# More heads projected at a stretch's entry, and the context's loads asked for in parts from the group before, in a decoder layer with a delta-rule scan

### What is the reference?

```
h = layernorm(x)
q, k, v = silu(conv4(h @ Wq)), silu(conv4(h @ Wk)) * DK**-0.5, silu(conv4(h @ Wv))   # causal, per channel, 16 heads of 128
a, beta, g = sigmoid(h @ Wa + ba), sigmoid(h @ Wb + bb), sigmoid(h @ Wg)
for t in range(512):                                   # delta rule, one state (v x k) for each head
    err = S k_t - v_t
    S   = a_t * S - (beta_t * err) k_t^T
    o_t = S q_t
x = x + (norm(o) * g) @ Wo
kk, vv = heads(ctx @ Wk2.T + bk), heads(ctx @ Wv2.T + bv)          # context: 1024 rows, 16 heads of 32
k' = relu(kk @ Wkf.T) * mask ;  kv = sum over rows of k'^T vv ;  ksum = sum of k'
x = x + (q' kv / (q' ksum)) @ Wo2.T + bo               # q' = relu(heads(layernorm(x) @ Wq2.T + bq) @ Wqf.T)
x = x + routed_ffn(layernorm(x))
```

### What was edited?

In stretch 0 the `enter` slot of the first group now holds the ticks of three heads in place of one, in stretches 1 and 2 those of two. VectorE now convolves the heads that are ready at that point in the `enter` slot (two in stretch 0, one in 1 and 2): before the first chunk's start in group 0, after it and before `updates_read` in stretches 1 and 2. In the last stretch, the first chunk has two context ticks in place of five. The context's loads, all asked for at the last stretch's entry before, are now asked for in the last group of stretch 2 in three parts (three of the four k-tiles of the key and value weights and the context's rows; the value bias and the query weights; the feature weights), and the last k-tile at the entry. The three clears that they need went from VectorE at the entry to GpSimd in the group before.

```diff
--- before.py
+++ after.py
@@ -98,43 +98,46 @@
 TICKS_PER_CHUNK = 7
 
 
-def tick_count(g, slot, more):
+ENTER_HEADS = {-1: 1, 0: 3, 1: 2, 2: 2}
+
+
+def tick_count(w, g, slot, more):
 
     kind = slot[0]
     if not more:
-        return int(kind == "step" and slot[2] < 5)
+        return int(kind == "step" and slot[2] < (2 if g == 0 and slot[1] == 0 else 5))
     if kind == "step":
         return int(slot[2] < TICKS_PER_CHUNK)
     if kind == "enter":
-        return PIECES if g == 0 else 0
+        return PIECES * ENTER_HEADS[w] if g == 0 else 0
     return 0
 
 
 TICKS = {}
-for _more in (False, True):
+for _w in range(NWIN):
     _at = 0
     for _g in range(NG):
         for _s in SLOTS:
-            TICKS[_more, _g, _s] = range(_at, _at + tick_count(_g, _s, _more))
-            _at = TICKS[_more, _g, _s].stop
-
-assert TICKS[True, NG - 1, ("step", 1, TICKS_PER_CHUNK - 1)].stop >= LAST_TICK
-
-
-def conv_chunk(h):
-
-    ends = [TICKS[True, n // NCK, ("step", n % NCK, CH - 1)].stop for n in range(NG * NCK)]
-    return next(n for n in range(NG * NCK) if ends[n] > h * PIECES + CONV_AT)
-
-
-HEADS_AT = {n: [h for h in range(NH) if conv_chunk(h) == n] for n in range(-1, NG * NCK)}
+            TICKS[_w, _g, _s] = range(_at, _at + tick_count(_w, _g, _s, _w + 1 < NWIN))
+            _at = TICKS[_w, _g, _s].stop
+
+assert all(TICKS[_w, NG - 1, ("step", 1, TICKS_PER_CHUNK - 1)].stop >= LAST_TICK for _w in range(NWIN - 1))
+
+
+def conv_chunk(w, h):
+
+    ends = [TICKS[w, 0, ("enter",)].stop] + [TICKS[w, n // NCK, ("step", n % NCK, CH - 1)].stop for n in range(NG * NCK)]
+    return next(n for n in range(-1, NG * NCK) if ends[n + 1] > h * PIECES + CONV_AT)
+
+
+HEADS_AT = {(w, n): [h for h in range(NH) if conv_chunk(w, h) == n] for w in range(NWIN - 1) for n in range(-1, NG * NCK)}
 GATE_STEP, KEYS_STEP, VALUES_STEP = 0, 1, 2
-assert conv_chunk(NH - 1) + 1 < 2 + (NG - 1) * NCK
-
-
-def ticks_of(g, slot, more=True):
-
-    return TICKS[more, g, slot]
+assert all(conv_chunk(w, NH - 1) + 1 < 2 + (NG - 1) * NCK for w in range(NWIN - 1))
+
+
+def ticks_of(w, g, slot):
+
+    return TICKS[w, g, slot]
 
 
 CONTEXT = [("cT", 0, 0)]
@@ -143,7 +146,7 @@
     CONTEXT += [(_kind, _st, _i) for _kind in ("k", "v", "kf") for _i in range(2)]
     CONTEXT += [("kv", _st - 1, _i) for _i in range(2)] if _st else []
 CONTEXT += [("kv", NST - 1, _i) for _i in range(2)]
-assert TICKS[False, NG - 1, SLOTS[-1]].stop >= len(CONTEXT)
+assert TICKS[NWIN - 1, NG - 1, SLOTS[-1]].stop >= len(CONTEXT)
 
 
 
@@ -173,6 +176,11 @@
 STATE_READ_AT = ("step", 3, 2)
 GRAM32_AT = ("step", 3, 3)
 KEYS_AT = ("step", 3, 4)
+
+
+CONTEXT_LOADS = {NGT - NG - 1: {("step", 0, 1): "rows", ("step", 2, 6): "weights", ("node", 3): "features"},
+                 NGT - NG: {("enter",): "rest"}}
+CTX_LOADS = 9
 
 
 def groups_width(G):
@@ -235,7 +243,7 @@
             if slot in PART_AT and out_before(G) is not None:
                 items += out_tiles(out_before(G), PART_AT[slot])
             if not more:
-                items += [(CONTEXT[t], "A") for t in ticks_of(g, slot, more) if t < len(CONTEXT) and CONTEXT[t][0] != "kv"]
+                items += [(CONTEXT[t], "A") for t in ticks_of(G // NG, g, slot) if t < len(CONTEXT) and CONTEXT[t][0] != "kv"]
     for part in range(NORM_PARTS):
         items += out_tiles(NGT - 1, part)
     return items
@@ -520,7 +528,7 @@
         def slab(block, w):
 
             scan, more = w >= 0, w + 1 < NWIN
-            ticks_at = lambda g, slot: ticks_of(g, slot, more)
+            ticks_at = lambda g, slot: ticks_of(w, g, slot)
             renorm = w + 2 < NWIN
             c, cn = w % 2, (w + 1) % 2
             QW, QN = width(w), width(w + 1)
@@ -644,8 +652,8 @@
                         pack_rows(G + 1)
                     if slot[0] == "node" and N + NSLOT < NGT * NCK:
                         spread_rows(N + NSLOT)
-                    if not more and slot == ("enter",) and G == G0:
-                        context_loads()
+                    if G in CONTEXT_LOADS and slot in CONTEXT_LOADS[G]:
+                        context_loads(CONTEXT_LOADS[G][slot])
                     if not more and G - G0 in products and slot in WO_AT and WO_AT[slot] + WO_SLOTS < NH:
                         h = WO_AT[slot]
                         sp.wait_ge(wo_used, h + 1)
@@ -656,20 +664,30 @@
                         for h in range(NH):
                             sp.dma_start(sh.last_wo[h], wo[h]).then_inc(wo_last, 16)
 
-                def context_loads():
-
-                    sp.wait_ge(ag_full, heads_by(w))
-                    sp.wait_ge(work_full, ring.at[("UT", G0 - 1, NCK - 1)] + 1)
-                    for st in range(2):
-                        sp.dma_start(sh.cx[:, st, :], ctx_in[st * P:(st + 1) * P, :]).then_inc(cx_in[st], 16)
-                    sp.dma_start(sh.WK, w6[W_KEY]).then_inc(ctx_loaded, 16)
-                    sp.dma_start(sh.WV, w6[W_VALUE]).then_inc(ctx_loaded, 16)
-                    sp.dma_start(sh.bv, rows3[0:HID].partition_broadcast(P)).then_inc(ctx_loaded, 16)
-                    sp.wait_ge(ctx_zero, 2)
-                    for h in range(4):
-                        sp.dma_start(sh.featk[h * XD:(h + 1) * XD, h * XF:(h + 1) * XF], wfeat[1]).then_inc(ctx_loaded, 16)
-                    sp.dma_start(sh.WQ, w6[W_QUERY]).then_inc(wq_loaded, 16)
-
+                def keys_and_values(k0, k1):
+
+                    sp.wait_ge(work_full, ring.at[("UT", NGT - NG - 2 + k1 // KT, NCK - 1)] + 1)
+                    sp.dma_start(sh.WK[:, k0:k1], w6[W_KEY][:, k0:k1]).then_inc(ctx_loaded, 16)
+                    sp.dma_start(sh.WV[:, k0:k1], w6[W_VALUE][:, k0:k1]).then_inc(ctx_loaded, 16)
+
+                def context_loads(part):
+
+                    if part == "rows":
+                        keys_and_values(0, KT - 1)
+                        for st in range(2):
+                            sp.dma_start(sh.cx[:, st, :], ctx_in[st * P:(st + 1) * P, :]).then_inc(cx_in[st], 16)
+                        return
+                    if part == "weights":
+                        sp.wait_ge(ag_full, NH * NWIN)
+                        sp.dma_start(sh.bv, rows3[0:HID].partition_broadcast(P)).then_inc(ctx_loaded, 16)
+                        sp.dma_start(sh.WQ, w6[W_QUERY]).then_inc(wq_loaded, 16)
+                        return
+                    if part == "features":
+                        sp.wait_ge(ctx_zero, 1)
+                        for h in range(4):
+                            sp.dma_start(sh.featk[h * XD:(h + 1) * XD, h * XF:(h + 1) * XF], wfeat[1]).then_inc(ctx_loaded, 16)
+                        return
+                    keys_and_values(KT - 1, KT)
                     sp.wait_ge(og_ready, NG - 1)
                     sp.wait_ge(heads_ready, heads_by(w))
                     sp.wait_ge(values_ready, heads_by(w))
@@ -1076,7 +1094,7 @@
 
                 def keep_sums():
 
-                    act.wait_ge(ctx_zero, 3)
+                    act.wait_ge(ctx_zero, 2)
                     act.wait_ge(kv_used, NST)
                     for i in range(2):
                         for e in range(2):
@@ -1196,7 +1214,7 @@
                     if slot[0] == "node" and QW == 2:
                         keep_outputs(G * NCK + slot[1])
                     if more and slot[0] == "step" and slot[2] == GATE_STEP:
-                        for h in HEADS_AT[G % NG * NCK + slot[1] - 1]:
+                        for h in HEADS_AT[w, G % NG * NCK + slot[1] - 1]:
                             gate(h)
 
                 if scan:
@@ -1365,6 +1383,13 @@
 
                         pool.wait_ge(work_by["D"], ring.count(("M32", G, groups_width(G) - 1)))
                         nc.gpsimd.memset(mL32[:], 0.0).then_inc(cleared, 1)
+                    if slot == ("step", 3, 6) and G + 1 == NGT - NG:
+
+                        pool.wait_ge(ag_full, NH * NWIN)
+                        nc.gpsimd.memset(sh.featk, 0.0).then_inc(ctx_zero, 1)
+                        pool.wait_ge(heads_ready, NH * NWIN)
+                        chain.link(nc.gpsimd.memset(sh.vext, 1.0))
+                        nc.gpsimd.memset(sh.KVb, 0.0).then_inc(ctx_zero, 1)
                     if slot == ("enter",):
                         decays_to_ends(G)
                     if slot == ("step", 0, 3) and (G + 1) % NG:
@@ -1453,7 +1478,7 @@
                 def between(g, ck):
 
                     if more:
-                        for h in HEADS_AT[g * NCK + ck]:
+                        for h in HEADS_AT[w, g * NCK + ck]:
                             for tap in range(TAPS - 1):
                                 convolve(h, tap)
 
@@ -1632,7 +1657,7 @@
                     if kind == "step":
                         step(g, *slot[1:])
                         if more and slot[2] in (KEYS_STEP, KEYS_STEP + 1):
-                            for h in HEADS_AT[g * NCK + slot[1] - 1]:
+                            for h in HEADS_AT[w, g * NCK + slot[1] - 1]:
```

(17 more changed lines are left out.)

### What does the profiler show before the change?

One profiled execution on the slowest core, in us unless ns is written; L12 is line 12 of the kernel. 1 busy time (PEld: TensorE's weight loads), 2 busy tenths in 40 slices (PEclk: granted clock), 3 DMA queues, 4 the chain that ended last, 5 costly groups with the idle time before them and its releaser, 6 DMA issues. The chain is left out here.

```text
span 1072.3 us, 17671 instructions; the slowest of 8 cores (1060.3 to 1072.3 us)
## 1 busy us (share of the span) xinstructions
PE 869.1 (81%) x6084; PEld 742.7 (69%) x6084; DVE 686.4 (64%) x2258; ACT 300.0 (28%) x807; POOL 545.8 (51%) x932
## 2 busy tenths in 40 slices
PE   4862688887798899779789887689898996578897
PEld 4862687776797888568678775478667885356683
DVE  2861867767597787868898988636636568214221
ACT  2440223322242333223333432114222332012210
POOL 3341865657476566666577667517646656000000
PEclk9986668785798798688989995579999898588999
DMA  7846456453567666474857621652222114139000
GB/s 218 257 125 140 95 119 93 143 121 95 141 138 183 94 210 131 128 163 128 164 157 162 178 65 51 161 171 51 85 77 55 50 46 137 65 123 340 1 1 20
DMA packets 48616, 130.89 MB, mean 122 GB/s; under 512 B 13648, under 2 KB 15888, under 8 KB 46864
## 3 DMA queue, kind: packets, MB, share of 16 engines
q1 hardware_dynamic: 45552, 126.61, 45.9%
q10 hardware_dynamic: 2976, 3.16, 1.0%
HBM read 127.60 MB, written 2.36 MB: 121 GB/s over the span
## 5 line engine op out<-in xcount | busy, mean ns | idle before, releaser
L1292 POOL TENSOR_TENSOR gs<-gs,D 128x336 f32<-128x336 f32 (+3 forms) x128 | 130.1, 1036 | 73.7 <-DMA gs<-packed_rows 73.7
L1535 DVE TENSOR_TENSOR tmp<-gs,ec 128x240 f32<-128x240 f32 (+7 forms) x480 | 121.7, 254 | 51.6 <-POOL gs L1292 36.8
L1538 DVE TENSOR_TENSOR ec<-ec,tmp 128x240 f32<-128x240 f32 (+7 forms) x480 | 128.7, 268 | 16.5
L1216 POOL TENSOR_TENSOR D<-D,A 128x32 f32<-128x32 f32 (+6 forms) x224 | 100.3, 448 | 16.1 <-DVE u L1554 0.4
L752 PE MATMUL qkvb<-xnT,wt 128*128 128x131 f32 x576 | 90.6, 316 | 9.2 <-DVE z L1416 8.3
L752 PE MATMUL yacc<-xnT,wt 128*128 128x131 f32 x576 | 85.9, 304 | 10.3 <-DVE z L1416 9.9
L752 PEld LDWEIGHTS qkvb<-xnT,wt 128*128 128x128 f32 x576 | 85.0, 226 | 12.8 <-issue 11.3
L752 PE MATMUL ag<-xnT,wt 128*128 128x128 f32 x672 | 93.0, 288 | 0.0
L752 PEld LDWEIGHTS yacc<-xnT,wt 128*128 128x128 f32 x576 | 80.5, 216 | 13.9 <-issue 12.5
L1335 POOL TENSOR_TENSOR mL<-mL,mask 128x256 f32<-128x256 f32 (+2 forms) x48 | 30.2, 633 | 114.3 <-ACT mL L1152 111.1
L752 PEld LDWEIGHTS ag<-xnT,wt 128*128 128x128 f32 x672 | 86.3, 202 | 2.9 <-issue 0.5
(11 more groups left out here) (224 smaller groups left out, 1686.0 us busy)
## 6 DMA issues: line engine op xcount, KB each, us to landing
wt<-in_wall SPq DMA_DIRECT2D x56, 512.0 KB, 5.0
wt<-in_wall SPq DMA_DIRECT2D x32, 768.0 KB, 6.1
gs<-packed_rows SPq DMA_DIRECT2D x32, 576.0 KB, 5.8
gs<-packed_rows SPq DMA_DIRECT2D x32, 280.0 KB, 6.1
wt<-in_wall SPq DMA_DIRECT2D x24, 256.0 KB, 4.8
Wgu<-in_wgu SPq DMA_DIRECT2D x2, 2816.0 KB, 26.1
bbc<-beta_rows SPq DMA_DIRECT2D x4, 1024.0 KB, 5.0
W<-in_w SPq DMA_DIRECT2D x3, 1024.0 KB, 12.4
```

What stands on the lines that cost most here:

```text
L1216: mul = lambda out, x0, x1: chain.link(nc.gpsimd.tensor_tensor(out, x0, x1, ALU.mult))
L1292: nc.gpsimd.tensor_tensor(g, g, view(D, N % 2 * ROWS + ROW_AT[t0], [1, n], [0, qw]), ALU.mult).then_inc(dg_ready, 1)
L1535: chain.link(tt(tm, view(gs, N % NSLOT * 2 * ROWS + QW * ROW_AT[t], [QW * ROW(t), NH], [1, wd]), view(ec, e0, [QW * CH, NH], [0, wd]), ALU ...
L1538: ins = tt(rest, rest, tm, ALU.subtract)
```

### What were the times without the change?

| what | value |
|---|---|
| time, median of 3 runs | 1076.69 us (1074.16 to 1094.81) |
| the profiled execution's own time | 1074.03 us |
| its span, slowest core | 1072.3 us (all cores 1060.3 to 1072.3) |
| granted clock of the cores | 0.847 to 0.862 |
| PE busy | 869.1 us (81%) |
| PEld busy | 742.7 us (69%) |
| DVE busy | 686.4 us (64%) |
| POOL busy | 545.8 us (51%) |
| ACT busy | 300.0 us (28%) |

### Faster or slower?

| what | before | after |
|---|---|---|
| median of 4 runs each | 1085.75 us (1074.16 to 1106.01) | 1097.2 us (1096.29 to 1124.01) |
| ratio after to before | | 1.02, 95% interval 1.0164 to 1.0236 |
| profiled execution, its own time | 1074.03 us | 1098.04 us |
| span of the slowest core | 1072.3 us | 1096.3 us |
| spans of the eight cores | 1060.3 to 1072.3 us | 1065.9 to 1096.3 us |

The account below looks back on a forecast made before the run. It took the kernel as a serial scan on VectorE with TensorE filled in between (busy 81%), and priced each entry: 4 + 2 + 12 - 2 = 16 us gained, 1076.7 to about 1060.5 us, range 1051 to 1070.

Parts of the forecast that it names:

- First entry: First stretch's entry: convolutions and two more heads' projections run in VectorE's 23.95 us idle time; about 4 us gained.
- Middle entries: Second and third stretch's entries: TensorE's 3.46 us wait goes, VectorE convolves before the updates; say 2 us gained together.
- VectorE's delay of some 7 us at the entry: Second and third stretch's entries: VectorE takes the group's updates some 7 us later, 2.8 us of it only moved.
- the gain of 1 us at each entry: Second and third stretch's entries: net of TensorE's wait gone and VectorE's later updates, about 1 us gained at each.
- Last entry: Last stretch's entry: earlier loads, fewer first-chunk ticks and clears off VectorE save TensorE's 10 us idle and some more, 12 us.
- The forecast 2 us for the early loads' traffic in group 11: Group 11: the earlier context loads share the queues with the rows, giving 2 us back.
- The prediction's strongest way to slower: Convolution delays two entries by 7 us each; early loads, clears delay group 11's rows 20 us or more: 1085 us, 0.03.

### Why was the prediction wrong?

The scan has four stretches of four groups, numbered 0 to 15, and a group has four chunks; an entry is the start of a stretch. The forecast was added up from the entries, and none of its terms came out: -4, -2, and -12 + 2 us for the first, the two middle and the last entry, 16 us less in all. Measured over the scan were +6.4, +9.2 (5.7 and 3.5) and +3.4 us, 19.0 in all, by the ends of groups averaged over the cores.

**The main cause** is the heads at the entries, which bring work of the next window ahead of the scan's one serial path and get back less than they cost: the three stretches that have them are 15.6 us longer, of 19.0. With the heads alone put into the kernel the ratio to the kernel before was 1.025 (1.0089 to 1.0411) and the last stretch was unchanged (231.2 us both); with the context's part alone it was 1.0039 (0.9961 to 1.0116).

1. *First entry: two convolutions and two more heads' projections run while VectorE waits 24 us for the rows, which takes 3.8 us off the scan.* The convolutions did run there, but the 3.8 us did not come off: with three heads at the entry two others are ready behind the first chunk, and VectorE convolves these there (1.89 us each), as it had convolved two before. Some of it returns later: groups 2 and 3 are 2.5 and 2.2 us shorter. The second step that failed is that the projections could run in the wait. Their weights were taken as present, but a head's weights are asked for by SyncE at a tick of the same program that first packs and spreads the rows. They went out at 100.1 us on the slowest core, and TensorE waited 18 to 21 us for them. The price wasn't TensorE's idle time, as it had been idle for 23 to 25 us at this place before, but what stood behind it: ScalarE can't run the first two heads' gates until it has taken the third head, and VectorE, whose first chunk now holds these heads' combination, waited 6.5 to 7.7 us for them. The first chunk took 16.0 us from its first step to its last updates where it had taken 3.7, and these came at 121.9 us in place of 110.0. The Trainium skill (PSUM — Partial Sum Buffer, section "Engine vs sequencer instructions") says that the queues of ScalarE, VectorE and GpSimd are strictly first in, first out; the trace agrees for ScalarE: the gates of the first two heads ran at 113.88 us, only after the third head's bank had been read at 112.03. With the weights asked for ahead of the rows the wait for the gates was gone, yet the chunk still ended at 119.9 us, since the rows came 1 to 2 us later and VectorE waited 5.1 us for GpSimd's root of the next window's normalisation, which the extra ticks had drawn into this chunk. With the normalisation alone put back to its old place the chunk took 12.0 us in place of 16.0. Both together were not run.

2. *Middle entries: TensorE's wait of 3.46 us for head 0's convolution goes, and VectorE's delay of some 7 us at the entry is mostly moved.* The prediction's own figures don't add up to the gain of 1 us at each entry that it took: of 7 us it called 2.8 moved, which leaves 4.2 lost against 3.46 won. VectorE waited 5.8 to 9.4 us and convolved for 2.7, and the first chunks of groups 4 and 8 grew by 4.3 and 5.1 us, near those 4.2. Two more steps failed. First, TensorE's wait didn't go. It went to the next head (3.46 and 4.47 us after), because two heads at the entry shift the whole line by one, and the first chunk still ends with two convolutions to do. Second, the return doesn't come in this chunk or the next. With the convolution alone drawn ahead, and one head at the entry, the first chunks were 3.4 and 5.2 us longer, but the second ones were 5.6 and 4.8 us shorter and the groups came out level (49.4 against 50.9 us, 56.1 against 55.8). With the second head it comes only where the projections end: groups 7 and 11 are 4.2 and 2.4 us shorter, and with the heads alone in the kernel they were 3.4 and 4.5 us shorter. So the advance of a head costs 4 to 5 us in the first chunk and gives 2 to 5 back at the end of the stretch.

3. *The same entries: what rides on the ticks.* The prediction left out that the normalisation of the window after the next hangs on the same tick numbers. In the second stretch it slid into group 4's second chunk, where VectorE waited 2.5 us for its root, and this chunk was 3.4 us longer. With the normalisation put back to its old place group 4 fell from 61.0 to 56.3 us, where before the change it had taken 50.9. The second stretch was 3.0 us shorter by it. The scan as a whole ended no sooner (929.3 us in place of 929.0), but 1.9 us of the difference lay in stretches that this edit leaves alone; so the cause is shown for group 4, and its share of the total isn't.

4. *Last entry: 10 us of TensorE's wait for the loads and some of the rest go, as the loads are asked for a group sooner.* The wait did go, from 6.9 to 11.4 us on the cores to none, and group 12 was 7.0 us shorter. Two steps failed. The loads weren't all complete sooner: the last quarter of both weights stood in SyncE's program behind the feature loads, these behind GpSimd's clears, and these behind GpSimd's own wait for the rows; it went out 7.5 us after the stretch's first transposes. With the loads early but five context ticks left in the first chunk, the wait was 7.1 to 11.6 us again. What removed it was the two ticks, which put the key products behind it. And a wait removed by moving work isn't a gain when the work comes back where it adds to the time: the three ticks (each a piece of the context's work) came back, 4.8 us in group 13 and 6.0 us in group 15, which took 50.6 us in place of 44.6 and 46.0 with the loads early and the ticks put back. TensorE's idle time in the stretch was 35.7 us before and 37.1 after (mean of the cores), its busy time 195.5 and 197.5. It was nearly full in group 13 (busy 61.9 us of 66.1 before, 64.3 of 70.9 after), but not in group 15 (30.9 of 44.6, then 35.3 of 50.6), where its work grew by 4.4 of the 6.0 us; why that group has no room for it in TensorE's idle time was not traced. The forecast 2 us for the early loads' traffic in group 11 is left open: the group took 50.4 us in the full change and 48.3 with the heads alone, 2.1 less, but with the context's part alone it took 52.2 against 52.8 before.

The prediction's strongest way to slower, 1085 us at a chance of 0.03 for over 2%, named that the convolution ahead of the updates delays the scan by its full 7 us at two entries, and that early loads hold up the rows of group 11 by 20 us. The first half points to a real cost, but of 4.3 and 5.1 us, and that convolution alone was paid back one chunk later; the second didn't come, as group 11 was 2.4 us shorter. That the first entry could cost anything (6.4 us over the first stretch) was not among its ways to slower.

**What stays open.** Why group 1 is 3.2 us longer behind the first entry's chunk wasn't traced. Whether the context's part alone makes the kernel slower or leaves it as it was is inside its interval; by groups the last stretch was 3.4 us longer in the full change and 6 alone. A kernel that asks for the last k-tile ahead of the feature loads wasn't tried.

### What carries over to other kernels?

Before idle time is counted as room for work, follow that work's own inputs: which queue asks for its data, what stands ahead in that queue's program, and which later instruction of each in-order engine stands behind it. Drawing one item of a steady line ahead shifts the whole line; here it cost 4 to 5 us at once and returned 2 to 5 only where the line ended, and at once only when one item fewer was left in the next place. And a wait that goes because its work was put later can come back later, in groups where the engine is nearly full or at the end of the line: look at the last group, not at the first.

### What did the runs show that was not expected?

A stall of TensorE costs a second time through the clock. In the changed kernel's slowest core TensorE did 1.09 us of work between 89.0 and 108.1; in the stretch behind it the granted clock was 0.50, the lower level (1.2 GHz), and in the next one it rose to 0.85. Then TensorE stood still for another 8.7 us, and the clock behind that was 0.50 again (columns: length, busy time of each engine and count, PEclk, share of the DMA engines, GB/s):

```profile
89.00:108.10 19.10, 1.09 (x10) 0.90 (x9) 3.76 (x14) 1.18 (x3) 3.39 (x7) 0.60 0.43 84
108.10:112.00 3.90, 3.87 (x17) 3.87 (x18) 0.00 (x0) 0.00 (x0) 0.88 (x2) 0.50 0.53 210
112.00:116.30 4.30, 4.27 (x32) 4.08 (x31) 1.94 (x7) 2.30 (x7) 1.72 (x4) 0.85 0.56 148
116.30:125.00 8.70, 0.00 (x0) 0.00 (x0) 5.89 (x22) 0.55 (x2) 5.17 (x13) 0.72 0.45 139
125.00:130.00 5.00, 4.50 (x19) 4.26 (x20) 4.65 (x18) 1.00 (x3) 3.28 (x8) 0.50 0.02 5
```

Sixteen matmuls of the same shape took 3.86 us behind the first stall (108.14) and 1.97 us one head later (113.41), so the low clock cost 1.9 us on that head. A stall at this place is not new, though: the kernel before had one of 23.0 to 24.9 us there on the eight cores, and on its slowest core the lower clock behind it. What the change added around the first chunk is a second one, of 8.8 us on every core.

```profile
87.00:110.50 23.50, 0.03 (x1) 0.00 (x0) 5.86 (x24) 0.37 (x1) 6.62 (x16) 0.55 0.61 108
110.50:115.50 5.00, 4.52 (x20) 4.29 (x21) 4.66 (x18) 1.00 (x3) 4.61 (x11) 0.50 0.22 33
```
